# A decoder layer on one core: expert blocks of 128 rows in pairs, with re-ordered head, drain and tail

### Which function is being tuned?

```python
# x: (16, 128, 128), context: (16, 128, 96)
x = _layernorm(x + attn(x, Wq, Wk, Wv, Wo))          # elu+1 features, cumulative sums of k v^T and of k
x = _layernorm(x + xattn(x, ctx, Wv, bv, Wt, bt))    # dots / (|v| |t|), 128 x 128 of each sequence

def ffn(x, gate_w, w1, b1, w2, b2):                  # 8 experts, 128 -> 512 -> 128
    T, D = B * S, 128
    xf = x.reshape(T, D)
    gate_scores = jax.nn.softmax(xf @ gate_w, axis=-1)
    topk_scores, topk_idx = jax.lax.top_k(gate_scores, 2)
    topk_scores = topk_scores / jnp.sum(topk_scores, axis=-1, keepdims=True)
    h = jax.nn.gelu(jnp.einsum('td,edf->etf', xf, w1) + b1[:, None, :], approximate=False)
    y = jnp.einsum('etf,efd->etd', h, w2) + b2[:, None, :]
    y_sel = y[topk_idx.T, tok[None, :]]
    return jnp.einsum('kt,ktd->td', topk_scores.T, y_sel).reshape(B, S, D)

x = _layernorm(x + ffn(x, ...))
```

### What does the change do?

- A slot holds two blocks of 128 rows, each with an expert of its own; 39 blocks make 20 slots. First-layer matmuls and gelus go over 128 columns, and each block has its own load of rows, its own register loads and its own bias.
- The first table has 6 slots, planned from the counts of pairs 0 to 4, and the drain of the last pairs is woven into the first experts in place of most of the dummy matmuls.
- The ring of row buffers has 6 places instead of 4; a buffer is free again when its results are weighted.
- Weights are doubled and the token's row itself is added to the weighted result, so that the two scattered results sum up to twice (token + experts): no kept copy, and one addition a group at the end. The epsilon of the last norm grows fourfold.
- Head: dummy matmuls at the start, the context's projection moved from in front of the first scan into the first steps of the pipeline, its norms and rows a step later, the load of w2 and of the biases behind step 2.
- Tail: GpSimd adds nothing, and the last tile is normed by VectorE.

```diff
-    SLOTS = TOP * T // ET + EXPERTS - 1
-    RING = 4
+    BLOCKS = TOP * T // P + EXPERTS - 1
+    SLOTS = -(-BLOCKS // 2)
+    RING = 6
...
-    LEFT = 2
-    EARLY = (TOP * 2 * P * (PAIRS - LEFT) - EXPERTS * (ET - 1) + ET - 1) // ET
-    DUMMIES = EXPERTS - 1
+    COUNTED = (PAIRS - 4, PAIRS - 1)
+    EARLY = (TOP * 2 * P * (COUNTED[0] + 1) - EXPERTS * (P - 1)) // (2 * P)
+    STAGES = [(0, EARLY), (EARLY, SLOTS)]
+    DUMMIES = 2 * SLOTS - TOP * T // P
...
+        HB = [[[bank[2 * h + s][:, f * P:(f + 1) * P] for f in range(FC)] for s in range(2)] for h in range(2)]
...
             def load_row(j, i, r):
-                at_least(sp, xe_ps, j - RING + 1)
-                at_least(sp, wrow_ok, j - RING + 1)
-                row = first_rows[j] if isinstance(j, int) and j < RING else row_of(sp, j)
-                sp.dma_start(xrow[r].rearrange("p t c -> p (t c)"),
-                             x_rows[bass.ds(row, ET), :].rearrange("(p t) c -> p (t c)", p=P)).then_inc(ld_row[r], 16)
+                at_least(sp, yw_ok, 2 * (j - RING + 1))
+                for s in range(2):
+                    row = row_of(sp, 2 * j + s)
+                    sp.dma_start(xrow[r][:, s, :], x_rows[bass.ds(row, P), :]).then_inc(ld_row[r], 16)
...
+            def warm_up():
+                pe.wait_ge(vconsts, 1)
+                for _ in range(WARM_UPS):
+                    pe.matmul(GATE[:, 0:P], ones16[:, :], ones16[:, :], start=True, stop=True)
...
+            warm_up()
             project(0, 0, 0)
-            ctx_project()
             pipeline(pe, step)
...
+            def layer1(j, i, r, s, e):
                 pe.wait_ge(xe_ok, j + 1)
-                at_least(pe, g_ok, FC * (j if early(j) or at(j, EARLY) else j - 1))
+                at_least(pe, g_ok, 2 * FC * (j if early(j) or at(j, EARLY) else j - 1) - FC * (1 - s))
...
                 for f in range(FC):
-                    o = h_bank(j, r)[f]
+                    o = h_bank(j, r)[s][f]
                     hi = w1_hi[:, bass.ds(e * FF + f * P, P)]
-                    pe.matmul(o, hi, xeT[r % 2][:, 0:ET], start=True, stop=False)
-                    pe.matmul(o, hi, xeT[r % 2][:, ET:2 * ET], start=False, stop=False)
-                    last = pe.matmul(o, w1_lo[:, bass.ds(e * FF + f * P, P)], xeT[r % 2][:, 0:ET], start=False, stop=True)
+                    pe.matmul(o, hi, xeT[r % 2][:, s * P:(s + 1) * P], start=True, stop=False)
+                    pe.matmul(o, hi, xeT[r % 2][:, ET + s * P:ET + (s + 1) * P], start=False, stop=False)
+                    last = pe.matmul(o, w1_lo[:, bass.ds(e * FF + f * P, P)], xeT[r % 2][:, s * P:(s + 1) * P],
+                                     start=False, stop=True)
                 last.then_inc(h_ps, 1)
...
+            turn(0)
+            cross_dots(L)
+            keep_warm(4)
+            ready()
+            first_layer(0)
+            turn(1)
+            turn_x2(L - 1, 0)
+            second_layer(0)
+            gate(L - 1)
+            first_layer(1)
+            turn(2)
+            second_layer(1)
+            positions(L - 1, 0)
+            first_layer(2)
+            turn_x2(L, 2)
+            turn(3)
             gate(L)
...
+            second_layer(2)
+            first_layer(3)
+            positions(L, 1)
+            turn(4)
+            second_layer(3)
+            for j in range(4, EARLY - 1):
+                first_layer(j)
+                turn(j + 1)
+                second_layer(j)
+            first_layer(EARLY - 1)
+            second_layer(EARLY - 1)
+            turn(EARLY)
+            for j in range(EARLY, SLOTS):
+                if j + 1 < SLOTS:
+                    turn(j + 1)
+                first_layer(j)
+                if j > EARLY:
+                    second_layer(j - 1)
+            second_layer(SLOTS - 1)
...
             def gelu(j, i, r):
-                e = act.value_load(e_i[0:1, bass.ds(j, 1)], min_val=0, max_val=EXPERTS - 1)
-                act.wait_ge(h_ps, j + 1)
+                planned(act, j)
                 at_least(act, y2_ps, j - 1)
-                for f in range(FC):
-                    act.activation(g_sb[r % 2][:, f * ET:(f + 1) * ET], h_bank(j, r)[f], ACT.Gelu,
-                                   bias=b1_sb[:, bass.ds(e * FC + f, 1)], scale=1.0 / W1_SCALE).then_inc(g_ok, 1)
+                for s in range(2):
+                    e = act.value_load(e_i[0:1, 2 * j + s:2 * j + s + 1], min_val=0, max_val=EXPERTS - 1)
+                    act.wait_ge(h_ps, 2 * j + s + 1)
+                    for f in range(FC):
+                        act.activation(g_sb[r % 2][:, s * FF + f * P:s * FF + (f + 1) * P], h_bank(j, r)[s][f], ACT.Gelu,
+                                       bias=b1_sb[:, bass.ds(e * FC + f, 1)], scale=1.0 / W1_SCALE).then_inc(g_ok, 1)
...
             def give(j, i, r):
...
+                for s in range(2):
+                    dve.wait_ge(y2_ok, 2 * j + s + 1)
+                    dve.scalar_tensor_tensor(out=y_sb[r][:, s, :], in0=ysum[:, s, :], scalar=wrow[r][:, s:s + 1],
+                                             in1=xrow[r][:, s, 0:P], op0=ALU.mult, op1=ALU.add).then_inc(yw_ok, 1)
...
-                dve.tensor_tensor(z[:, t0:t1, :], z1[:, t0:t1, :], x2_all[:, t0:t1, :], ALU.add).then_inc(z_ok, 1)
+                dve.wait_ge(ld_y[q], 16 * TOP)
+                dve.tensor_tensor(z[:, t0:t1, :], y_in[:, 0, t0:t1, :], y_in[:, 1, t0:t1, :], ALU.add).then_inc(z_ok, 1)
```

More of the change, by code:

```diff
@@ L170, in decoder_layer @@
         used = sb("used", [P, EXPERTS + 1])
[L171 to L177, removed]
+        past = sb("past", [P, 2 * SLOTS, EXPERTS])
+        jumps = sb("jumps", [P, 2 * SLOTS, EXPERTS])
+        ej = sb("ej", [P, 2 * SLOTS])
+        jumped = sb("jumped", [P, 2 * SLOTS])
+        row_j = sb("row_j", [P, 2 * SLOTS])
+        row_i = sb("row_i", [P, 2 * SLOTS], I32)
+        e_i = sb("e_i", [P, 2 * SLOTS], I32)
         def cut_up(buffer, width):
@@ L290, in at, with slot, planned @@
             return isinstance(n, int) and n == k
[L292 to L313, removed]
+        def slot(step, j):
+            step(j, j // RING, j % RING)
+        def planned(eng, j):
+            for k, (j0, j1) in enumerate(STAGES):
+                if j == j0:
+                    eng.wait_ge(table_ok, 2 * (k + 1))
         def wait_apart(eng, *pairs):
@@ L538, in give_back @@
                                             y_sb[r][:, t, :], None).then_inc(returned[r], 16)
[L540 to L547, removed]
+            for j in range(SLOTS):
+                slot(give_back, j)
             for q, (t0, t1) in enumerate(GROUPS):
-                if q + 1 in POOL_GROUPS:
-                    add_choices(q + 1)
                 pool.wait_ge(mv3_ok, t1)
-                pool.tensor_scalar(ve3[:, t0:t1], mv3[:, t0:t1, 1], LN_EPS, None, ALU.add).then_inc(ve3_ok, 1)
+                pool.tensor_scalar(ve3[:, t0:t1], mv3[:, t0:t1, 1], TOP * TOP * LN_EPS, None, ALU.add).then_inc(ve3_ok, 1)
                 pool.wait_ge(ve3_ok, q + 1)
@@ L558, in _, with ctx_project @@
         def _(pe):
-            def ctx_project():
+            def warm_up():
+                pe.wait_ge(vconsts, 1)
+                for _ in range(WARM_UPS):
+                    pe.matmul(GATE[:, 0:P], ones16[:, :], ones16[:, :], start=True, stop=True)
+            def ctx_project(chunks):
                 pe.wait_ge(ld_ctx, 16 * CTX_LOADS)
-                for c in range(T // 512):
+                for c in chunks:
                     pe.matmul(bank[4 + c][0:XH, :], wt[:, :], ctx_sb[:, c * 512:(c + 1) * 512],
@@ L661, in gate @@
                 pe.wait_ge(pos_read, m + 1)
-                if at(m, PAIRS - LEFT):
-                    pe.wait_ge(cnt_read, 1)
+                if isinstance(m, int) and m - 1 in COUNTED:
+                    pe.wait_ge(cnt_read, COUNTED.index(m - 1) + 1)
                 for t in range(2):
@@ L678, in positions @@
                     last = pe.matmul(o, ones16[:, :], macc[p][:, :], start=False, stop=True)
-                if at(m, PAIRS - LEFT - 1) or at(m, PAIRS - 1):
+                if isinstance(m, int) and m in COUNTED:
                     pe.wait_ge(macc_ok, m + 2)
@@ L723, in step @@
                 if at(n, 1):
+                    ctx_turn()
+                if at(n, 2):
                     ctx_row(2)
@@ L730, in step @@
                     cum_kv(n, 3)
+                if at(n, 0):
+                    ctx_project((2, 3))
+                if at(n, 1):
+                    ctx_row(1)
+                if at(n, 2):
+                    pe.wait_ge(itnrow_ok, 4)
+            warm_up()
             project(0, 0, 0)
-            ctx_project()
             pipeline(pe, step)
@@ L739, in keep_warm @@
                 for _ in range(count):
-                    pe.matmul(HB[1][FC - 1], w1_hi[:, 0:P], w1_hi[:, 0:ET], start=True, stop=True)
+                    pe.matmul(bank[3][:, 0:ET], w1_hi[:, 0:P], w1_hi[:, 0:ET], start=True, stop=True)
```

(179 more changed lines are left out.)

240 lines of the change are left out of this document (90 added, 150 removed).

### What does the profiler show before the change?

The page is one execution under the profiler, slowest core; times in us unless marked ns, Lnnn a source line. Parts: engine busy times, 40 slices in busy tenths (PEclk is TensorE's granted clock), DMA queues, the critical chain, the costliest instruction groups (busy, mean ns, idle before and its releaser), DMA issues.

```text
span 256.2 us, 5383 instructions
## 1 busy us (share of the span) xinstructions
PE 194.1 (76%) x1314; PEld 144.2 (56%) x1315; DVE 152.2 (59%) x578; ACT 112.2 (44%) x273; POOL 122.0 (48%) x143
## 2 busy tenths in 40 slices
PE   2799999787796959686986689799999999920000
PEld 1147675344453635454665588789999999920000
DVE  0255969898879788896567653244433344322960
ACT  2464255343534433332752444545556655500171
POOL 8405011202818365463773774535555555570760
PEclk9999999999999999999999999999999999985555
DMA  6999974051351608070213122212222221016531
GB/s 182 338 311 328 332 255 155 0 186 45 97 173 57 214 10 259 0 228 3 63 34 110 59 75 84 85 41 85 86 80 77 83 82 60 35 52 195 148 107 51
DMA packets 31349, 31.17 MB, mean 122 GB/s; under 512 B 3217, under 2 KB 27793, under 8 KB 31233
## 3 DMA queue, kind: packets, MB, share of 16 engines
q1 hardware_dynamic: 26224, 23.66, 30.9%
q0 software_dynamic: 2528, 5.22, 5.8%
q10 hardware_dynamic: 2576, 2.06, 2.8%
HBM read 13.10 MB, written 16.78 MB: 117 GB/s over the span
## 4 chain that ended last, share of the span: by engine, by line
PE 41%; DVE 16%; issue 15%; POOL 15%; DMA 5%; ACT 3%; POOLq 1%; ACTq 1%; DVEq 1%
PE ps L810 15%; POOL x_rows L492 8%; PE ps L794 4%; PE ps L796 4%; PE ps L795 4%; PE ps L608 3%; DMA bt<-b_t_dram 3%; PE ps L564 2%; POOL ivn L482 2%; PE ps L582 2%; PE ps L780 2%; DVE kv L1065 1%; PE ps L570 1%; DMA y_in<-y_rows 1%; DVE st L1157 1%
## 5 line engine op out<-in xcount | busy, mean ns | idle before, releaser
L537 POOL DMA_INDIRECT y_rows<-prod,ridx x46 | 44.0, 957 | 34.1 <-DVE ridx L1406 26.5
L1002 ACT ACTIVATE g_sb<-ps,b_sb 128x256 f32<-128x256 f32 x92 | 36.0, 474 | 29.8 <-PE ps L796 29.8
L810 PE MATMUL ps<-w_sb,g_sb 128*128 x368 | 45.2, 276 | 0.0
L810 PEld LDWEIGHTS ps<-w_sb,g_sb 128*128 128x128 f32 x368 | 42.9, 192 | 0.8 <-issue 0.5
L492 POOL DMA_INDIRECT x_rows<-pay,rowi x32 | 35.4, 1105 | 11.6 <-issue 7.5
L1416 DVE TENSOR_TENSOR ysum<-ps,b_sb 128x256 f32<-128x256 f32 x23 | 9.8, 425 | 44.9 <-PE ps L810 44.9
L608 PE MATMUL ps<-kv,upto 128*128 128x512 f32 x64 | 32.9, 617 | 1.0 <-DVE kv L1065 1.0
L794 PE MATMUL ps<-xeT,w_hi 128*128 128x256 f16 x92 | 25.2, 273 | 4.2 <-DVE xeT L1400 1.5
L795 PE MATMUL ps<-xeT,w_hi 128*128 128x256 f16 x92 | 25.1, 273 | 0.0
L796 PE MATMUL ps<-xeT,w_lo 128*128 128x256 f16 x92 | 25.1, 273 | 0.0
L1099 DVE TENSOR_TENSOR prod<-qn,ps 128x512 f32<-128x512 f32 x32 | 21.6, 682 | 3.0 <-PE ps L608 1.9
(11 more groups left out here) (156 smaller groups left out, 366.3 us busy)
## 6 DMA issues: line engine op xcount, KB each, us to landing
x_rows<-padding SPq DMA_DIRECT2D x9, 1040.0 KB, 6.0
kv<-x_rows SPq DMA_DIRECT2D x23, 130.0 KB, 2.1
w_raw<-w_dram SPq DMA_DIRECT2D x1, 2048.0 KB, 9.6
xT_sb<-xT_dram SPq DMA_DIRECT2D x8, 128.0 KB, 3.5
x_sb<-x_dram SPq DMA_DIRECT2D x8, 128.0 KB, 2.6
x_all<-pay SPq DMA_DIRECT2D x8, 128.0 KB, 2.2
x_rows<-padding SPq DMA_DIRECT2D x1, 910.0 KB, 5.2
ctx_sb<-ctxT_dram ACTq DMA_DIRECT2D x1, 768.0 KB, 6.3
```

Of the source, the lines that this page charges most:

```text
L537: pool.indirect_dma_start(y_rows, bass.IndirectOffsetOnAxis(ap=ridx[r][:, t:t + 1], axis=0), y_sb[r][:, t, :], None).then_inc(returned[r], 16)
L810: last = pe.matmul(y_bank(j, r)[:, t * P:(t + 1) * P], g, w2_sb[:, bass.ds(e * FF + f * P, P)], start=(f == 0), stop=(f == FC - 1))
L1002: act.activation(g_sb[r % 2][:, f * ET:(f + 1) * ET], h_bank(j, r)[f], ACT.Gelu, bias=b1_sb[:, bass.ds(e * FC + f, 1)], scale=1.0 / W1_SCA ...
```

### How long did it take before?

| | |
|---|---|
| median of 3 runs | 258.43 us |
| profiled execution, its time and its span | 258.1 us, 256.2 us |
| PE, PEld busy | 194.1 us, 144.2 us |
| DVE, ACT, POOL busy | 152.2 us, 112.2 us, 122.0 us |
| DMA moved | 31.17 MB, mean 122 GB/s |

### What was expected?

The prediction took TensorE to bind the expert stage. From 258.4 us it took 11 (experts), 3 (head) and 2.5 (tail), giving 242, and 241 with shorter padding traffic; range 232 to 251 us.

### Faster or slower?

The edit cost 8.1% of the run time.

The change made the kernel slower: 277.47 us against 260.81 us (medians of 10 runs each), a ratio of 1.081 with a 95% interval of 1.0751 to 1.0869. All runs after (276.26 to 278.96 us) lie above all runs before (255.12 to 265.07 us). The prediction was 241 us, in 232 to 251.

A forecast was written before the change was run, and what follows sets the result against it.

The forecast's parts named there:

- two terms of the expert stage: Expert stage: six early serial slots at about 5 us each, then fourteen at 3.55 us with 1.5 for the last gelus.
- 128 columns cost half of 256, weights hide: First layer on TensorE: 24 matmuls of 128 columns replace 12 of 256, weight loads hide, slot stays near 3.3 us.
- strongest way to slower: Expert stage: 128-column matmuls cost as much as 256-column ones, slots 4.6 us, total 262 us; slower overall was given 0.06.
- Smaller gelus and a second register load may add 0.2 to 0.4 us to 3.3, so 3.55 us a slot: Expert slots: eight smaller gelus and a mid-layer register load add an estimated 0.2 to 0.4 us; 3.55 us taken.
- the 51 us that were counted: Last fourteen expert slots: 3.55 us each plus 1.5 for the last gelus, taking the stage from 162 to 213 us.
- Six early slots at about 5 us: Start of expert stage: six serial slots, each waiting for its gelus, about 5 us each, ending at 162 us.
- First expert at about 132 us: Start of expert stage: first expert follows the last pair's cosines with fewer dummy matmuls ahead, at about 132 us.
- The head gives 3 us: Head: the context's projection, 5.80 us before the first scan, moves later on TensorE; 3 us counted as gain.
- The tail loses 2.5 us: Tail, 32.3 us after the last second layer: one of two additions per group goes, saving 2.5 us.
- wrong end: Expert stage before the change: last second layer taken to end at 223.9 us, 222.10 plus 1.80; gain counted 11 us.
- its own end of 213: Expert stage after the change: predicted to end at 213 us, after fourteen slots at 3.55 and 1.5 for last gelus.

### Why was the prediction wrong?

The main cause of the slowdown is the work on registers that a second expert in each slot gives TensorE's sequencer, the unit that reads the engine's instructions, does its loads and address sums and hands out the matmuls. Two blocks with experts of their own need two loads of an expert number into registers, and two sets of twelve sums that make the weights' addresses from them. A load keeps the sequencer for 0.7 to 0.8 us, in which no matmul is handed out; a group of three matmuls with its sums keeps it for 0.24 us where the array needs 0.17. So a slot took 4.9 us for which the array needs 3.4. With the registers of the first slot used throughout on TensorE (38 of 40 loads and 456 of 480 sums less; rows meet wrong experts) the changed kernel took 250.57 us instead of 277.47: 27 us, more than the whole slowdown of 17. With experts fixed in the program it took 251.32 us. How much of this is the loads and how much the sums, no run separates; two loads of 0.7 and 0.8 us would by themselves make up the 1.5 us of a slot, an estimate from the sequencer's records.

The two terms of the expert stage were too small by 18 us (the last 14 slots) and by 15 us (the six early ones), which is most of the 36 us between 241 and 277. Point by point:

- **"128 columns cost half of 256, weights hide": right.** The array took a matmul of 128 columns every 56 ns when its instructions were there. The kernel before, with its first layer cut into 128 columns, had slots of 3.40 us instead of 3.32. The rival that the prediction named as the strongest way to slower, 128-column matmuls at the price of 256, came near the slot's time (4.6 us foreseen, 4.9 measured) by a mechanism that was not at work.
- **"Smaller gelus and a second register load may add 0.2 to 0.4 us to 3.3, so 3.55 us a slot": the step that failed.** The last 14 slots took 69.1 us, 4.9 each, against the 51 us that were counted; without the register work they took 47.5 us, 3.40 each. The prediction priced gelus and load together as a small delay, with no row for it, and put the second expert's address sums at nothing. Both are time of a second resource, the sequencer, and the question was whether all of its work for a slot fits into the array's 3.3 us. In the kernel before it did: its records of one slot run from 178.7 to past 181.2 us of 3.3, with one load. Doubling the loads alone, in the kernel before, made slots of 3.61 us; doubling the first layer's matmuls alone, 3.40; loads, sums and matmuls all doubled made 4.9. Moving the second load in front of the first layer left the last 14 slots at 68.8 us.
- **"Six early slots at about 5 us": too short.** They took 44.9 us, 7.5 each. The register work is 5 us of that (40.0 without it). The rest is put down, from the trace alone, to the serial order and to the work of the drain, which finishes the last pairs: TensorE waits 2.0 us for ScalarE's norm of the last pairs and 2.8 us for VectorE's results, and after such gaps two second layers ran in stretches with a granted clock of 0.56 and 0.53, in 3.3 and 3.7 us instead of 2.05. With most of the drain finished before the experts they still took 40.1 us.
- **"First expert at about 132 us": 135.8**, 7.8 us earlier than in the trace of the kernel before. (The sum took the head's 3 us off besides, which puts its own start at 129.) Of this start not all is worth anything: with most of the drain put back in front of the experts (282.46 us in all) they start 8.4 us later, but the first of the last 14 slots only 3.6 us later.
- **"The head gives 3 us": open.** In the trace of the kernel after, the first scan's matmul starts at 9.7 instead of 14.6 us, but the first scatter of rows at 66.9 instead of 65.2 us. One pair of traces does not settle it: this scatter came at 65.3 to 67.0 us in five runs with the new head (mean 66.3), and at 65.2, 68.7 and 72.0 us in three with the old one (mean 68.6), whose granted clock from 20 to 26 us was 1.00, 0.62 and 0.67. So some 2 us may have been gained, from three runs an uncertain figure. Two things may have held the new head back in the traced execution: between 26 and 32 us the DMA stands nearly idle, since the loads of w2 now stand behind a wait in their queue, and the granted clock is 0.72 against 1.00. Which of them counts is not shown; no run took the head apart.
- **"The tail loses 2.5 us": right**, 30.2 to 27.4 us from the end of the last second layer to the end of the span.
- The sum was also taken from a wrong end: the second layer at 222.10 us is the last one that the chain names, not the last that runs, which ends at 226.0 us. By its own end of 213 the plan would have gained 13 us there, not 11.

The head again, the kernel before and then the kernel after, 26 to 32 us (borders and length in us; PE, PEld, DVE, ACT and POOL busy in us with their instructions in brackets; granted clock, DMA share, GB/s):

```profile
26.00:32.00 6.00, 6.00 (x32) 3.99 (x33) 5.83 (x14) 1.84 (x4) 0.00 (x0) 1.00 1.11 332
```

```profile
26.00:32.00 6.00, 6.00 (x27) 4.44 (x28) 3.05 (x6) 0.38 (x1) 2.94 (x1) 0.72 0.05 15
```

Without nearly all of TensorE's register work the changed kernel was at 250.57 us, 10 us below the kernel before on the same chip (260.64) and just inside the range of 232 to 251. The plan for the expert stage did not hold even so: from the first expert matmul to the end of the last second layer that run took 87.5 us for 20 slots, against 82.4 us for the 23 before, as the early slots took 40.0 us instead of 30. It gained by an earlier first expert (134.2 instead of 143.6 us) and a shorter tail (27.1 instead of 30.2 us).

### What carries over to other kernels?

An engine whose addresses come from registers has two budgets for each step of a loop: what its array or lanes need, and what its sequencer needs for loads, sums and handing out; add up both from the trace before the step is cut finer. Here the loads and sums of one expert a slot were hidden (slots of 3.32 to 3.40 us); a second expert made the slot 1.5 us longer, in 14 slots 21 us, while three slots fewer at 3.3 us save 10. When an experiment takes a register load away, read in its trace what went with it: a value that is kept also leaves out the sums that are made from it. If an engine stands still in a steady stretch while no other is full, and the chain of waits names a producer that had long been done, look at the sequencer's own records.

### What did the runs show of the hardware?

- A register load on TensorE takes about 0.7 us before the first address sum behind it (300 ns for the load itself, 151 and 18 ns for the range check, and gaps), and the sequencer hands out nothing in that time: behind the load at 209.9 us the array stood still for 0.65 us.
- Groups of three fp16 matmuls with an address sum and an addition each came 0.24 us apart when they were handed out just in time, and 0.17 us apart when they had been handed out ahead.
- TensorE's register work for two experts a slot took 27 us from a kernel of 277 us: 250.57 us with 38 of 40 loads and 456 of 480 address sums gone, 251.32 us with all of them gone. Twice the matmuls of half the columns, with the loads and sums of one expert, made slots of 3.40 us instead of 3.32.
- The granted clock of TensorE was 0.50, the lower of its two levels (1.2 GHz), for five microseconds behind five in which it was busy for 2.37, and 0.53 on average for 3.6 us behind 3.2 us in which it was busy for 0.43.
